# Eight feed-forward passes of four tiles each, with the second layer norm's statistics taken in the pass

**Profiler page.** How to read it: one execution, slowest core, us unless ns; L and a number is a source line. 1 busy time by engine, 2 the same in 40 slices (tenths; PEclk the granted TensorE clock), 3 DMA queues, 4 the chain that set the end, 5 groups by cost and what they waited for, 6 DMA issues and landing times.

```text
span 6797.9 us, 80912 instructions; the slowest of 8 cores (6778.9 to 6797.9 us)
## 1 busy us (share of the span) xinstructions
PE 5975.1 (88%) x31241; PEld 2929.8 (43%) x31241; DVE 957.1 (14%) x2389; ACT 648.2 (10%) x1080; POOL 168.9 (2%) x207
## 2 busy tenths in 40 slices
PE   2156667879998999899999999999999899999998
PEld 1133334534444444444444444444444444455555
DVE  1144445530002000200020011001000200020000
ACT  0000000011001100111011001010101010011000
POOL 0000001010000000000000000000000000000000
PEclk7577778889999999999999999999999999999999
DMA  9999960024444444444344444444444444433333
GB/s 142 115 125 127 126 101 33 31 81 148 153 154 141 151 153 154 143 150 152 146 153 151 155 147 145 155 149 150 147 155 149 145 152 151 155 115 124 121 123 109
DMA packets 143339, 913.94 MB, mean 134 GB/s; under 512 B 16048, under 2 KB 16112, under 8 KB 65920
## 3 DMA queue, kind: packets, MB, share of 16 engines
q1 hardware_dynamic: 119808, 738.25, 31.3%
q0 software_dynamic: 23168, 170.52, 16.0%
HBM read 975.29 MB, written 126.35 MB: 162 GB/s over the span
## 4 chain that ended last, share of the span: by engine, by line
PE 77%; DMA 11%; DVE 4%; another core or an unknown queue 4%; issue 2%; POOL 1%; ACT 0%; DVEq 0%; POOLq 0%; SPq 0%; ACTq 0%
PE Z L856 52%; PE Z L895 6%; DMA a_x<-x_ext 5%; DMA p_w12r<-w12s 5%; PE Z L795 5%; PE Z L809 5%; PE Z L593 3%; PE Z L865 2%; POOL a_xm L544 1%; PE Z L529 1%; PE Z L656 1%; PE Z L628 1%; PE Z L764 1%; DVE a_wot L537 0%
## 5 line engine op out<-in xcount | busy, mean ns | idle before, releaser
L856 PE MATMUL Z<-f_aT,p_wbig 128*128 128x512 bf16 x8192 | 1827.0, 379 | 1.1 <-ACT f_bT L876 1.0
L856 PE MATMUL Z<-f_bT,p_wbig 128*128 128x512 bf16 x8192 | 1826.7, 379 | 0.1
L856 PEld LDWEIGHTS Z<-f_aT,p_wbig 128*128 128x128 bf16 x8192 | 801.1, 98 | 968.7 <-issue 5.2
L856 PEld LDWEIGHTS Z<-f_bT,p_wbig 128*128 128x128 bf16 x8192 | 801.4, 98 | 967.0 <-issue 2.1
L910 DVE TENSOR_SCALAR f_o3T<-Z,p_s 128x512 f32<-128x512 f32 (+1 forms) x64 | 49.1, 767 | 4059.7 <-PE Z L895 3441.0
L593 PE MATMUL Z<-a_lnfm,a_wq 128*128 128x256 bf16 (+1 forms) x1088 | 173.8, 335 | 490.6 <-DVE a_wot L537 434.4
L795 PE MATMUL Z<-f_lnfm,p_w12r 128*128 128x512 bf16 x2048 | 501.1, 382 | 95.6 <-DMA p_w12r<-w12s 90.5
L809 PE MATMUL Z<-f_lnfm,p_w12r 128*128 128x512 bf16 x2048 | 498.4, 380 | 7.8 <-DVE f_ost L928 7.8
L895 PE MATMUL Z<-f_aT,p_wbig 128*128 128x512 bf16 x2048 | 457.8, 379 | 0.3 <-DMA p_wbig<-w3s 0.3
L593 PEld LDWEIGHTS Z<-a_lnfm,a_wq 128*128 128x128 bf16 x1088 | 126.6, 121 | 538.7 <-issue 500.3
L795 PEld LDWEIGHTS Z<-f_lnfm,p_w12r 128*128 128x128 bf16 x2048 | 190.7, 98 | 371.6 <-issue 171.3
(11 more groups left out here) (92 smaller groups left out, 2444.3 us busy)
## 6 DMA issues: line engine op xcount, KB each, us to landing
p_wbig<-h1s SPq DMA_DIRECT2D x256, 1024.0 KB, 5.0
p_wbig<-h2s SPq DMA_DIRECT2D x256, 1024.0 KB, 4.9
p_w12r<-w12s SPq DMA_DIRECT2D x256, 512.0 KB, 3.4
p_wbig<-w3s SPq DMA_DIRECT2D x64, 1024.0 KB, 5.0
h1s<-h1b POOLq DMA_DIRECT2D x8, 4096.0 KB, 197.3
h2s<-h2b POOLq DMA_DIRECT2D x8, 4096.0 KB, 107.7
a_x<-x_ext POOLq DMA_DIRECT2D x33, 512.0 KB, 46.0
xms<-a_xm POOLq DMA_DIRECT2D x33, 512.0 KB, 3.1
```

The lines of the kernel that those rows point to most:

```text
L856: N0=N0: e.matmul(zb[:, 0:N0], wbig[ws][:, ic * 128:ic * 128 + 128], src[:, ic * TPMAX:ic * TPMAX + N0], start=(ic == 0), stop=(ic == NHC ...
```

**Timings so far.**

| what | value |
|---|---|
| time, median of 2 runs | 7525.35 us (7355.2 and 7695.5) |
| the profiled execution's own time | 6799.51 us |
| its span, slowest core | 6797.9 us |
| spans of the 8 cores | 6778.9 to 6797.9 us |
| mean granted TensorE clock: whole span / 1459 to 1500 us / 5230 to 5978 us | 0.942 / 0.77 / 0.99 |
| busy: TensorE / VectorE / ScalarE / GpSimd | 88% / 14% / 10% / 2% |
| DMA busy, 0 to 300 us / 300 to 1005 us / 1000 to 1459 us | 1.00 / 0.94 / 0.10 |
| ScalarE table loads | 17, 1283 ns each: 1 in attention, 16 in the feed-forward passes |

**Task.**

```python
x = x + attn(layernorm(x))        # windows of 128 every 64
n = layernorm(x)                  # mean and variance over the 1024 features, eps 1e-5
h = silu(n @ w1.T * s1) * (n @ w2.T * s2)   # 1024 -> 4096
h = gelu(h @ h1.T * sh1)                    # 4096 -> 4096
h = gelu(h @ h2.T * sh2)                    # 4096 -> 4096
x = x + h @ w3.T * s3                       # 4096 -> 1024
```

**Patch.** The feed-forward passes go over the 32 tiles that the core owns, shifted by the 64 tokens of the edge, in 8 passes of four. `xms` becomes a plain array of rows, and a tile that is loaded again takes halves of two stored tiles. The statistics of the second layer norm leave `wo_tile` and are taken in `ffn_stage_a`, from the tile loaded again. At the start, the first two tiles of x are loaded before the weights of the projections, and the weights of keys and values before tiles 2 and 3.

```diff
-TPMAX = 640
-FFN_PASSES = [list(range(4 * p, 4 * p + 4)) for p in range(7)] + [[28, 29, 30, 31, 32]]
+TPMAX = 512
+NTF = 32
+FFN_PASSES = [list(range(4 * p, 4 * p + 4)) for p in range(8)]
...
-    xms = nc.dram_tensor("xms", [NT, 128, D], F32).ap()
+    xms = nc.dram_tensor("xms", [TEXT, D], F32).ap()
...
-    cast_w("wq", wq_s)
     load_x(0)
     load_x(1)
...
-    load_x(2)
-    load_x(3)
+    cast_w("wq", wq_s)
+    cast_w("wk", wk_s)
+    cast_w("wv", wv_s)
     sm = E("gp", lambda e: e.dma_start(out=bq8[:], in_=bq_in),
...
-    cast_w("wk", wk_s)
+    load_x(2)
+    load_x(3)
+    cast_w("wo", wo_s)
...
         pl = E("po", lambda e, u=u: e.tensor_add(
             xmst[u % 2][:], wotmp[u % 2][:], xr[u % 7][:]),
             waits=[ev, xle[u],
-                   xmid_spill[u - 2] if u >= 2 else None,
-                   xmst_read[u - 2] if u >= 2 else None], inc=po)
+                   xmid_spill[u - 2] if u >= 2 else None], inc=po)
...
-        e1 = E("dv", lambda e, u=u: e.bn_stats(
-            st12[u % 2][:, 0:6], xmst[u % 2][:, 0:512]), waits=[pl], inc=dv)
-        e2 = E("dv", lambda e, u=u: e.bn_stats(
-            st12[u % 2][:, 6:12], xmst[u % 2][:, 512:1024]), waits=[e1], inc=dv)
-        xmst_read[u] = e2
-        ea = E("dv", lambda e, u=u: e.bn_aggr(
-            mv33[:, 2 * u:2 * u + 2], st12[u % 2][:]), waits=[e2], inc=dv)
-        ep = E("dv", lambda e, u=u: e.tensor_scalar_add(
-            vepsw[u % 2][:], mv33[:, 2 * u + 1:2 * u + 2], EPS),
-            waits=[ea, xmid_stats[u - 2] if u >= 2 else None], inc=dv)
-        el = E("ac", lambda e, u=u: e.activation(
-            lnvw[u % 2][:], vepsw[u % 2][:], AF.Ln, scale=1.0),
-            waits=[ep], inc=ac)
-        er = E("ac", lambda e, u=u: e.activation(
-            rstd33[:, u:u + 1], lnvw[u % 2][:], AF.Exp, bias=0.0, scale=-0.5),
-            waits=[el], inc=ac)
...
             reload_ev[t] = E("gp", lambda e, t=t, r=r: e.dma_start(
-                out=xmr[r][:], in_=xms[t]),
-                waits=[xmid_spill[t], xmr_free[r]], inc=gd, inc_by=16)
+                out=xmr[r][:], in_=xms[HALO + t * 128:HALO + (t + 1) * 128, :]),
+                waits=[xmid_spill[t], xmid_spill[t + 1], xmr_free[r]],
+                inc=gd, inc_by=16)
...
-            en = E("dv", lambda e, t=t, r=r, k=k: e.tensor_scalar(
-                flntm[k % 2][:], xmr[r][:], mv33[:, 2 * t:2 * t + 1],
-                rstd33[:, t:t + 1], ALU.subtract, ALU.mult),
-                waits=[rl, xmid_stats[t], flntm_free[k % 2]], inc=dv)
+            s1 = E("dv", lambda e, r=r, k=k: e.bn_stats(
+                fst[k % 2][:, 0:6], xmr[r][:, 0:512]), waits=[rl], inc=dv)
+            s2 = E("dv", lambda e, r=r, k=k: e.bn_stats(
+                fst[k % 2][:, 6:12], xmr[r][:, 512:1024]), waits=[s1], inc=dv)
+            sa = E("dv", lambda e, k=k: e.bn_aggr(
+                fmv[k % 2][:], fst[k % 2][:]), waits=[s2], inc=dv)
+            sp_ = E("dv", lambda e, k=k: e.tensor_scalar_add(
+                fveps[k % 2][:], fmv[k % 2][:, 1:2], EPS),
+                waits=[sa, f_el_ring[k % 2]], inc=dv)
+            el = E("ac", lambda e, k=k: e.activation(
+                flnv[k % 2][:], fveps[k % 2][:], AF.Ln, scale=1.0),
+                waits=[sp_], inc=ac)
+            er = E("ac", lambda e, k=k: e.activation(
+                frstd[k % 2][:], flnv[k % 2][:], AF.Exp, bias=0.0, scale=-0.5),
+                waits=[el, f_en_ring[k % 2]], inc=ac)
+            f_el_ring[k % 2] = el
+            en = E("dv", lambda e, r=r, k=k: e.tensor_scalar(
+                flntm[k % 2][:], xmr[r][:], fmv[k % 2][:, 0:1],
+                frstd[k % 2][:], ALU.subtract, ALU.mult),
+                waits=[er, flntm_free[k % 2]], inc=dv)
+            f_en_ring[k % 2] = en
...
-            if t == 0:
...
-            else:
-                stv = E("gp", lambda e, t=t, k=k: e.dma_start(
-                    out=out_h[t * 128 - 64:t * 128 + 64, :], in_=ost[k % 2][:]),
-                    waits=[ad], inc=gd, inc_by=16)
+            stv = E("gp", lambda e, t=t, k=k: e.dma_start(
+                out=out_h[t * 128:(t + 1) * 128, :], in_=ost[k % 2][:]),
+                waits=[ad], inc=gd, inc_by=16)
```

More of the change, by code:

```diff
@@ L195, in build_nc @@
     id_f = ar.al("p_idf", [128, 128], F32)
-    mv33 = ar.al("p_mv33", [128, 2 * NT], F32)
-    rstd33 = ar.al("p_rstd33", [128, NT], F32)
     w12r = [ar.al(f"p_w12r{i}", [128, 2 * NIC * 128], BF16) for i in range(2)]
@@ L227, in build_nc @@
     veps = [ar.al(f"a_veps{i}", [128, 1], F32) for i in range(2)]
-    vepsw = [ar.al(f"a_vepsw{i}", [128, 1], F32) for i in range(2)]
-    lnvw = [ar.al(f"a_lnvw{i}", [128, 1], F32) for i in range(2)]
     attn_end = ar.mark()
@@ L240, in build_nc @@
     ost = [ar.al(f"f_ost{i}", [128, D], F32) for i in range(2)]
+    fst = [ar.al(f"f_st{i}", [128, 12], F32) for i in range(2)]
+    fmv = [ar.al(f"f_mv{i}", [128, 2], F32) for i in range(2)]
+    fveps = [ar.al(f"f_veps{i}", [128, 1], F32) for i in range(2)]
+    flnv = [ar.al(f"f_lnv{i}", [128, 1], F32) for i in range(2)]
+    frstd = [ar.al(f"f_rstd{i}", [128, 1], F32) for i in range(2)]
     ffn_end = ar.mark()
@@ L271, in cast_w @@
     def cast_w(name, dst):
-        wcast[name] = E("gp", lambda e, d=dst, s=w_in[name]:
-                        e.dma_start(out=d[:], in_=s), inc=gd, inc_by=16)
-    cast_w("wq", wq_s)
+        ev = E("gp", lambda e, d=dst, s=w_in[name]:
+               e.dma_start(out=d[:], in_=s), inc=gd, inc_by=16)
+        wcast[name] = (ev,)
     load_x(0)
@@ L294, in build_nc @@
                       e.dma_start(out=d[:], in_=s), inc=gd, inc_by=16)
-    cast_w("wv", wv_s)
     for nm, dst, src in [("bob", bo_b, bo_in), ("s1", s1_s, s1_in),
@@ L300, in build_nc @@
                       e.dma_start(out=d[:], in_=s), inc=gd, inc_by=16)
-    cast_w("wo", wo_s)
     conv_jobs = []
@@ L359, in build_nc @@
     xmid_spill = [None] * NT
-    xmid_stats = [None] * NT
-    xmst_read = [None] * NT
     def next_proj():
@@ L533, in wo_tile @@
                     start=(ic == 0), stop=(ic == NIC - 1)),
-                    waits=([outsb_ev[u % 4], wcast["wo"], bank_free[pi]]
+                    waits=([outsb_ev[u % 4], *wcast["wo"], bank_free[pi]]
                            if ic == 0 else []),
@@ L546, in wo_tile @@
             waits=[ev, xle[u],
-                   xmid_spill[u - 2] if u >= 2 else None,
-                   xmst_read[u - 2] if u >= 2 else None], inc=po)
+                   xmid_spill[u - 2] if u >= 2 else None], inc=po)
         wotmp_free[u % 2] = pl
         xfree[u % 7] = pl
-        e1 = E("dv", lambda e, u=u: e.bn_stats(
-            st12[u % 2][:, 0:6], xmst[u % 2][:, 0:512]), waits=[pl], inc=dv)
-        e2 = E("dv", lambda e, u=u: e.bn_stats(
-            st12[u % 2][:, 6:12], xmst[u % 2][:, 512:1024]), waits=[e1], inc=dv)
-        xmst_read[u] = e2
-        ea = E("dv", lambda e, u=u: e.bn_aggr(
-            mv33[:, 2 * u:2 * u + 2], st12[u % 2][:]), waits=[e2], inc=dv)
-        ep = E("dv", lambda e, u=u: e.tensor_scalar_add(
-            vepsw[u % 2][:], mv33[:, 2 * u + 1:2 * u + 2], EPS),
-            waits=[ea, xmid_stats[u - 2] if u >= 2 else None], inc=dv)
-        el = E("ac", lambda e, u=u: e.activation(
-            lnvw[u % 2][:], vepsw[u % 2][:], AF.Ln, scale=1.0),
-            waits=[ep], inc=ac)
-        er = E("ac", lambda e, u=u: e.activation(
-            rstd33[:, u:u + 1], lnvw[u % 2][:], AF.Exp, bias=0.0, scale=-0.5),
-            waits=[el], inc=ac)
-        xmid_stats[u] = er
-        sp = E("gp", lambda e, u=u: e.dma_start(out=xms[u], in_=xmst[u % 2][:]),
-               waits=[pl], inc=gd, inc_by=16)
+        sp = E("gp", lambda e, u=u: e.dma_start(
+            out=xms[u * 128:(u + 1) * 128, :], in_=xmst[u % 2][:]),
+            waits=[pl], inc=gd, inc_by=16)
         xmid_spill[u] = sp
@@ L597, in attn_group @@
                         start=(ic == 0), stop=(ic == NIC - 1)),
-                        waits=([lnfm_ev[g % 2], wev, bank_free[pi],
+                        waits=([lnfm_ev[g % 2], *wev, bank_free[pi],
                                 qk_war if oc == 0 else None]
@@ L632, in v_proj @@
                         start=(ic == 0), stop=(ic == NIC - 1)),
-                        waits=([lnfm_ev[g % 2], wcast["wv"], bank_free[pi],
+                        waits=([lnfm_ev[g % 2], *wcast["wv"], bank_free[pi],
                                 v_war if (it == 0 and oh == 0) else None]
@@ L736, in build_nc @@
     ost_free = [None, None]
-    reload_ev = [None] * NT
+    reload_ev = [None] * NTF
     flntm_free = [None, None]
     fz4 = [None] * 4
+    f_el_ring = [None, None]
+    f_en_ring = [None, None]
     def emit_reload(t):
@@ L931, in ffn_pass @@
             zfree[2 + k % 2] = ad
-            if t == 0:
-                stv = E("gp", lambda e, k=k: e.dma_start(
-                    out=out_h[0:64, :], in_=ost[k % 2][64:128, :]),
-                    waits=[ad], inc=gd, inc_by=16)
[L936 to L939, removed]
```

(7 more changed lines are left out.)

**Predicted.** The feed-forward passes were taken as bound by TensorE. Terms -151 - 50 + 101 gave -100 us of 6798, 1.5% less; scaled to the timed runs, 7525 becomes 7420 us, range 6690 to 7600.

**Effect.** The kernel now needs 2.7% less time.

| | before | after |
|---|---|---|
| time, median of all runs | 7341.96 us (6806.56 to 7796.02, 10 runs) | 7123.92 us (6661.55 to 7655.25, 11 runs) |
| ratio to before | | 0.9734, 95% interval 0.9613 to 0.9855 |
| the profiled execution's own time | 6799.51 us | 6675.14 us |
| its span, slowest core | 6797.9 us | 6673.6 us |
| mean granted TensorE clock | 0.942 | 0.940 |

In many of the runs one die, or both, was granted a lower TensorE clock, which is why the medians lie so high; the ratios leave these runs out, and where a profile had such a die its rows are from a core of the other one. The kernel is faster; whether by more than 2%, the interval of the ratio (1.5 to 3.9%) does not decide. By the fastest execution of each, 6799.51 us before (the profiled one) and 6661.55 us after, it is 2.0%; by the two spans 1.8%.

What follows compares the result with a forecast made beforehand.

Steps and rivals of the forecast that it cites:

- 151 us: Last feed-forward pass: four tiles instead of five give back 146.5 us, one output tile less at the tail 4.9 us.
- 50 us gained: Attention behind the full DMA: VectorE freed of the residual's statistics and the wait for GpSimd, counted at 50 us.
- 101 us lost: Feed-forward passes: statistics and normalization now in front of each pass of TensorE, 101 us more in eight passes.
- these 75 us: Attention's 460 us behind the full DMA: some 16 tiles pay 4.8 us each on VectorE; 50 us counted as gain.
- 12.6: Start of each pass: a 2.8 us chain four times in a row plus one 1.28 us ScalarE table load, in us.
- The way to a slower time: Start of passes: longer pauses lower TensorE's clock, attention's gain stays hidden; 30 us lost a pass, about 7620 us.
- The order of the first loads: Start of the kernel: new load order counts nothing, since the same bytes go through a full DMA.
- Within 2%: Whole kernel: time after within 2% of before, chance 0.60; faster by over 2% 0.32, slower by over 2% 0.08.

**Why the prediction came out right, and which terms were mis-sized.**

**The main cause is the last feed-forward pass.** Before, its five tiles took 792.2 us from first transpose to last eviction. With the 32 tiles taken alone, and the statistics left in attention, the last pass took 642.5 us and the kernel 0.977 of the time before (0.9728 to 0.9812). The prediction had set 151 us for it, from the period of the four-tile passes and one output tile; measured were 149.7 us for the pass and, in the changed kernel, 25.8 - 22.3 = 3.5 us at the tail. That term was right.

**Moving the statistics brings nothing.** It gains in attention and gives it back at the start of the passes, where VectorE computes the statistics of each tile while TensorE waits. Moved alone, the kernel took 1.0028 of the time before (1.0006 to 1.005). The prediction had this sign (50 us gained, 101 us lost), but both terms were too small.

**Attention gained more than was counted: 86 us, not 50.** The prediction found the right place. Attention runs over the 33 tiles in 17 groups. At two places in each group VectorE waited 2.7 us for GpSimd's sum and then worked 2 us on the statistics, with the scores queued behind at one place and the next group's queries at the other. While the DMA was full this was hidden: that stage ended at 974.7 us before and at 973.6 us after. Behind it the prediction's step was "I count 50 of these 75 us, since TensorE waits for VectorE in only part of them", and that was too small: the rest of attention fell from 485.3 to 399.7 us. What it left out is TensorE's clock. The windows over this stage, before and after (us, busy us and count of TensorE, its weight loads, VectorE, ScalarE and GpSimd, granted TensorE clock, DMA share, GB/s):

```profile
974.00:1460.00 486.00, 373.74 (x2512) 227.43 (x2512) 265.40 (x791) 40.73 (x134) 62.47 (x55) 0.87 0.10 35
```

```profile
974.00:1373.00 399.00, 342.36 (x2511) 217.43 (x2508) 237.56 (x721) 34.71 (x100) 62.54 (x55) 0.94 0.13 44
```

The same matmuls (2512 and 2511 records) were busy 31 us less, at a granted clock of 0.94 instead of 0.87. That is over a third of the 86 us, and the sum held nothing for it. The other 55 us or so is idle time of TensorE that is gone, close to the 50 counted; but the share was a guess and no wait was worked out for it, so that is partly luck.

A share is also the wrong form. TensorE has about 2 us of slack at each of the two places and waits for what lies above it. With the statistics taken from the tile of x, so that the work stayed and the wait went, the rest of attention took 407.5 us; with a tiny instruction that only waits for the sum, 431.3 us; with both 485.3 us and with neither 399.7 us. The clock is seen in the same rows: before, 16 matmuls of the values took 3.62 us and the next 16, behind a wait of 3.09 us, 5.30 us; behind a wait of 0.97 us, 15 of them took 3.61 us.

The Trainium skill, page "PSUM — Partial Sum Buffer", section "Engine vs sequencer instructions", states that the queues of ScalarE, VectorE and GpSimd are strictly first in, first out. The trace agrees: before, the reduction of scores started at 1126.11 us, directly behind the statistics, though the last of the scores' 16 matmuls, 1.05 us in all from 1121.46 us, was over at 1122.5 us.

```profile
1126.11 0.29 DVE L430 TENSOR_REDUCE a_nmx<-Z 128x1 f32<-128x128 f32 x1
```

**The start of a pass cost 15.1 us, not 12.6.** The step was that the chain from statistics to normalization, 2.8 us in attention, stands four times in a row before each pass, with one table load of ScalarE. It was right: TensorE's gap grew from 1.3 to 4.2 us at three tiles (2.9 us each), and from 1.84 to 6.42 us at the first, where the table load of 1.28 us is added. That makes 13.3 us. The load stands in seven passes and not in eight, since pass 0 comes straight from attention, which uses the same table. TensorE's waits for the first weights grew, over the kernel, from 90.5 to 106.3 us, but the five-tile pass before had only 3.1 us of them; four-tile passes paid 12.5 us before and 13.3 us after. Of the 15.1 us that leaves about one. Some 0.6 us of it lies in the 32 transposes themselves, which were busy 8.6 us instead of 8.0 in the seventh pass; the rest is not accounted for.

The Trainium skill, page "ScalarE: Activation LUTs", section "What ACT_TABLE_LOAD costs", puts a change of set at 1283 ns for the load and about 1380 ns for a drain, 2.66 us in all. The load is 1.28 us here too, but behind 57.8 us of idle time of ScalarE no drain is on the path: VectorE waited 2.10 us for the first tile's result and 0.82 us for the others, 1.28 us more.

**The way to a slower time did not come about.** The prediction feared that the longer pauses would lower TensorE's clock into the pass, at 30 us a pass; in all a pass lost 15.1 us. The windows of the kernel after, over the start of the last pass and over what follows it (columns as in the windows above):

```profile
5999.06:6025.50 26.44, 13.08 (x56) 10.07 (x56) 17.44 (x49) 1.22 (x6) 0.54 (x1) 0.52 0.00 2
...
6026.00:6067.00 41.00, 36.30 (x168) 15.84 (x167) 9.87 (x12) 8.15 (x11) 1.60 (x3) 1.00 0.50 162
```

In the pause the clock did fall, to 0.52, close to the lower of its two levels (1.2 of 2.4 GHz); a pause of the kernel before had 0.69. But in the 41 us behind it, with the weights' matmuls, it was 1.00; between the two stand 32 output transposes, from 6020.4 us on, with hardly a gap. That those brought the clock back is likely, but it wasn't tried.

**The order of the first loads made no difference that shows**, as was said: the first projection began at 60.59 us instead of 39.28, but the full DMA let attention go on at 973.6 us instead of 974.7. In the experiments, all run on one chip, it went on at 985.4 us with the new order and at 983.0 to 985.0 us with the old. With the old order and the statistics moved, the rest of attention took 396.1 us, so the gain there is not the order's.

**The time itself.** The median of 7124 us lies in the range of 6690 to 7600 and under the 7420 that was likeliest. That says little of the sum, since the executions of the changed kernel alone spread from 6661.55 to 7655.25 us. "Within 2%" was given the best chance, 0.60; the ratio came out 2.7% lower, and its interval holds both sides of 2%. By the spans the sum had -100 us and -124.3 came. Its terms -151, -50 and +101 came out at about -153, -87 and +115, so the misses in attention (37 us) and at the starts (14 us) partly cancelled.

**What to carry to other kernels.**

A short instruction that waits, in the middle of an in-order engine's work, delays what stands behind it by its whole block, wait and work; the next engine pays the part of this that exceeds its slack. Look at when the next instruction that somebody needs could have started, and don't discount the block by a share. Where a pause on TensorE's path is taken away, the clock that comes back is a term of its own; read it from the same matmuls behind a short and a long gap. Before moving work out of a loop, see whether the new place has anything to hide it: here the same chain was worth 86 us in attention and cost 115 us at the starts of the passes, and the whole gain came from not computing the extra tile.

**What the runs showed of the hardware that was not expected.**

Two costs of the same place on VectorE did not add up: over the rest of attention 8 to 11 us for the work alone, 32 to 35 us for the wait alone, 84 to 89 us for both. And behind a gap of 3.09 us 16 matmuls took 5.30 instead of 3.62 us, while the start of the last pass, with a granted clock of 0.52, left nothing behind: it was 1.00 in the 41 us that followed.
